# Convolution kernel row: DFT product and state vector B off TensorE, spread through DRAM

## What was changed

B and the inverse DFT are no longer TensorE products. B: each partition holds a row of Vc (real and imaginary part) and all of Bp; GpSimd multiplies and halves the sum down in 5 steps, and one more adds the last two. Inverse DFT: GpSimd's four coefficients per partition are stored to DRAM as one row of 512 and read back to all 128 partitions; VectorE multiplies the DFT table (now 128 x 4 x 512, before 128 x 4 x 256) by that row in four operations, and reduces it along the last axis, so that each partition holds 4 elements of K. They are stored to DRAM as one row, copied to 128 rows by a DMA from DRAM to DRAM, and read back shifted as before. The two PSUM uses and ScalarE's two copies are gone.

```diff
-KAPPA_AT, KROW_AT = (5, "gate"), (6, "down")
+KAPPA_AT = (5, "gate")
+K_PRODUCTS_AT, K_SUMS_AT = (7, "gate"), (7, "up")
...
-    uses = [("fold", f) for f in FOLD_FIRST] + [("B",)]
+    uses = [("fold", f) for f in FOLD_FIRST]
...
-        dft_sb = put("dft_sb", [P, 4, D // 2])
-        even_odd = put("even_odd", [P, 2, D // 2])
-        vc_sb = put("vc_sb", [P, P])
-        krow = put("krow", [P, P + D])
+        dft_sb = put("dft_sb", [P, K_PARTS, D])
+        vc_sb = put("vc_sb", [P, 2, NS])
+        bprod = put("bprod", [P, 2, NS])
+        zeros = put("zeros", [1, P])
...
@@ ScalarE @@
-                        if first and (j, place) == KROW_AT:
-                            act.wait_ge(krow_ready, 1)
-                            nc.scalar.copy(even_odd[:, :, :],
-                                           sp[SPARE[("krow",)][0]][:, :].rearrange("p (a t) -> p a t", a=2)) \
-                                .then_inc(krow_copied, 1)
...
-            act.wait_ge(b_ready, 1)
-            nc.scalar.copy(bvec[:, :], sp[SPARE[("B",)][0]][:, 0:2]).then_inc(b_copied, 1)
...
@@ VectorE, in body, ahead of hidden_lo @@
+                        if first and (j, place) == K_PRODUCTS_AT:
+                            dve.wait_ge(dft_in, 16)
+                            dve.wait_ge(coef_row_in, 16)
+                            for h in range(K_PARTS):
+                                nc.vector.tensor_tensor(dft_sb[:, h, :], dft_sb[:, h, :], coef_row[:, :], ALU.mult) \
+                                    .then_inc(k_products, 1)
+                        if first and (j, place) == K_SUMS_AT:
+                            dve.wait_ge(k_products, K_PARTS)
+                            nc.vector.tensor_reduce(kcol[:, :], dft_sb[:, :, :], AXIS.X, ALU.add).then_inc(k_summed, 1)
...
@@ TensorE @@
-                bankt = take(0, ("B",), True)
-                pe.wait_ge(bvec_in, 32)
-                pe.matmul(bankt[:, 0:2], vc_sb[:, :], bp_sb[:, :], start=True, stop=True).then_inc(b_ready, 1)
...
-                if (j, place) == KROW_AT:
-                    bankt = take(0, ("krow",), True)
-                    pe.wait_ge(dft_in, 16)
-                    pe.wait_ge(coef_ready, 2)
-                    for c in range(4):
-                        half = slice(c // 2 * (D // 2), (c // 2 + 1) * (D // 2))
-                        mm = pe.matmul(bankt[:, half], coef[:, c:c + 1].to_broadcast([P, P]), dft_sb[:, c, :],
-                                       start=(c % 2 == 0), stop=(c % 2 == 1))
-                    mm.then_inc(krow_ready, 1)
...
@@ GpSimd @@
-            pool.wait_ge(b_copied, 1)
+            pool.wait_ge(bvec_in, 32)
+            for c in range(2):
+                then(tt(bprod[:, c, :], vc_sb[:, c, :], bp_sb[:, :], ALU.mult))
+            n = NS // 2
+            while n > 1:
+                then(tt(bprod[:, :, 0:n], bprod[:, :, 0:n], bprod[:, :, n:2 * n], ALU.add))
+                n //= 2
+            then(tt(bvec[:, :], bprod[:, :, 0], bprod[:, :, 1], ALU.add))
...
-            pool.wait_ge(krow_copied, 1)
-
-            then(tt(krow[:, P:P + D // 2], even_odd[:, 0, :], even_odd[:, 1, :], ALU.add))
-            then(tt(krow[:, P + D - 1:P + D // 2 - 1:-1], even_odd[:, 0, :], even_odd[:, 1, :], ALU.subtract))
-            tt(krow[:, P:P + 1], krow[:, P:P + 1], scal[:, 0:1], ALU.add).then_inc(krow_done, 1)
-            pool.wait_ge(krow_done, 1)
-            pool.dma_start(k_dram[:, :], krow[:, :]).then_inc(k_stored, 16)
-            pool.wait_ge(k_stored, 16)
-
-            shifted = bass.AP(tensor=k_dram, offset=P, ap=[[P + D - 1, P], [1, D]])
-            pool.dma_start(tz[:, :], shifted).then_inc(tz_in, 16)
+            pool.wait_ge(coef_ready, 2)
+            pool.dma_start(coef_dram[:].rearrange("(e p c) -> p e c", e=2, c=2), coef[:, :].rearrange("p (e c) -> p e c", e=2)) \
+                .then_inc(coef_stored, 16)
+            then(nc.gpsimd.memset(zeros[:, :], 0.0))
+            pool.dma_start(k_row[:, 0:P], zeros[:, :]).then_inc(k_stored, 16)
+            pool.wait_ge(coef_stored, 16)
+            pool.dma_start(coef_row[:, :], coef_dram[:].rearrange("(a l) -> a l", a=1).to_broadcast([P, D])) \
+                .then_inc(coef_row_in, 16)
             pool.wait_ge(xn_ready, RT)
             rows_rstd(1, 0)
             rows_rstd(1, 2)
+
+
+            pool.wait_ge(k_summed, 1)
+            tt(kcol[0:1, 0:1], kcol[0:1, 0:1], scal[0:1, 0:1], ALU.add).then_inc(k_done, 1)
+            pool.wait_ge(k_done, 1)
+            pool.dma_start(k_row[0, P:P + D].rearrange("(p h) -> p h", h=K_PARTS), kcol[:, :]).then_inc(k_stored, 16)
+            pool.wait_ge(k_stored, 2 * 16)
+            pool.dma_start(k_dram[:, :], k_row[:, :].to_broadcast([P, P + D])).then_inc(k_spread, 16)
+            pool.wait_ge(k_spread, 16)
+            shifted = bass.AP(tensor=k_dram, offset=P, ap=[[P + D - 1, P], [1, D]])
+            pool.dma_start(tz[:, :], shifted).then_inc(tz_in, 16)
             pool.wait_ge(tz_hi, 1)
```

More of the change, by code:

```diff
@@ L27 @@
 ACT = mybir.ActivationFunctionType
+AXIS = mybir.AxisListType
 F32 = mybir.dt.float32
@@ L179 @@
 RECIPROCAL_AT = [(2, "down"), (3, "down")]
-KAPPA_AT, KROW_AT = (5, "gate"), (6, "down")
+KAPPA_AT = (5, "gate")
+K_PRODUCTS_AT, K_SUMS_AT = (7, "gate"), (7, "up")
 TOEPLITZ_AT = (9, "up")
+K_PARTS = D // P
 def spare_uses():
-    uses = [("fold", f) for f in FOLD_FIRST] + [("B",)]
+    uses = [("fold", f) for f in FOLD_FIRST]
     for j in range(HT):
@@ L192, in spare_uses @@
                 uses.append(("kappa",))
-            if (j, place) == KROW_AT:
-                uses.append(("krow",))
     return uses
@@ L235, in s4_constants @@
     lanes = np.concatenate([cosc, mask, sign, powers, np.eye(P)], axis=1).astype(np.float32)
-    t = np.arange(L // 2) + 0.5
+    t = np.arange(L) + 0.5
     lc, ls = lane, np.where(lane == 0, L // 2, lane)
@@ L239, in s4_constants @@
     sin_rows = -np.sin(2 * np.pi * ((ls[:, None] * t[None, :]) % L) / L) / L
-    dft = np.concatenate([cos_rows, sin_rows]).reshape(4, P, L // 2).transpose(1, 0, 2).astype(np.float32)
+    dft = np.stack([cos_rows, sin_rows]).reshape(2, 2, P, P, K_PARTS).transpose(3, 4, 0, 2, 1).reshape(P, K_PARTS, L).astype(np.float32)
     return trig, lanes, np.ascontiguousarray(dft)
@@ L279, in build @@
         scales = put("scales", [P, 2, RT])
-        bp_sb = put("bp_sb", [P, 2])
+        bp_sb = put("bp_sb", [P, NS])
         scal = put("scal", [P, 2])
@@ L289, in build @@
         coef = put("coef", [P, 4])
+        kcol = put("kcol", [P, K_PARTS])
         assert base + top[0] <= nc.sbuf_usable_end
@@ L294, in build @@
         raw = at("raw", [P, 6, BLK], xt_off + 2 * DC * BLK * 4)
+        coef_row = at("coef_row", [P, D], xt_off + (2 * DC + 6) * BLK * 4)
         lr = at("lora_first", [P, LORA_FIRST], W13_AT[1, 7])
@@ L322, in build @@
         rows_1 = at("rows_1", [P, RT, D], W13_AT[1, rows_tile])
+        k_row = nc.dram_tensor("k_row", [1, P + D], F32, kind="Internal")
         k_dram = nc.dram_tensor("k_scratch", [P, P + D], F32, kind="Internal")
+        coef_dram = nc.dram_tensor("coef_scratch", [D], F32, kind="Internal")
         scales_dram = nc.dram_tensor("scales_scratch", [2, BLK], F32, kind="Internal")
@@ L376, in build @@
             sem, ("small_ready", "den_ready", "mag_ready", "inv_ready", "res_ready"))
[L377 to L380, removed]
+        v_ready, kappa_ready, kappa_copied, coef_ready = map(sem, ("v_ready", "kappa_ready", "kappa_copied", "coef_ready"))
+        coef_stored, coef_row_in = sem("coef_stored"), sem("coef_row_in")
+        k_products, k_summed, k_done, k_spread = map(sem, ("k_products", "k_summed", "k_done", "k_spread"))
+        tz_hi, tz_lo = sem("tz_hi"), sem("tz_lo")
         s4_step = sem("s4_step")
@@ L529, in _ @@
             sync.dma_start(scal[:, :], s4_scalars.to_broadcast([P, 2])).then_inc(s4_in, 16)
-            sync.dma_start(bp_sb[:, :], s4_bp).then_inc(bvec_in, 16)
-            sync.dma_start(vc_sb[:, :], s4_vc).then_inc(bvec_in, 16)
+            sync.dma_start(bp_sb[:, :], s4_bp.to_broadcast([P, NS])).then_inc(bvec_in, 16)
+            sync.dma_start(vc_sb[:, :, :], s4_vc).then_inc(bvec_in, 16)
             sync.wait_ge(spread_lo, 1)
@@ L671, in body @@
                             act.sem_inc(spare_free[SPARE[("kappa",)][0]], 1)
-                        if first and (j, place) == KROW_AT:
-                            act.wait_ge(krow_ready, 1)
-                            nc.scalar.copy(even_odd[:, :, :],
-                                           sp[SPARE[("krow",)][0]][:, :].rearrange("p (a t) -> p a t", a=2)) \
-                                .then_inc(krow_copied, 1)
-                            act.wait_ge(krow_copied, 1)
-                            act.sem_inc(spare_free[SPARE[("krow",)][0]], 1)
                         if first and (j, place) == TOEPLITZ_AT:
@@ L710, in _ @@
             hidden(0, 0)
-            act.wait_ge(b_ready, 1)
```

(23 more changed lines are left out.)

## The computation

```python
# x: (2, 1024, 512), 512 wide rows, all float32
xn = layernorm(x)
# S4 convolution along the 512 columns: one kernel K for all rows
B = Vc @ Bp                                   # 64 complex values
denom = g[:, None] - Lambda[None, :]          # g: 512 frequencies
cauchy = lambda v: (v[None, :] / denom).sum(-1)
k00, k01 = cauchy(Ct.conj() * B), cauchy(Ct.conj() * p)
k10, k11 = cauchy(q.conj() * B), cauchy(q.conj() * p)
at_roots = c * (k00 - k01 * (1.0 / (1.0 + k11)) * k10)
K = ifft(at_roots, 512).real                  # 512 numbers
s = causal_convolution(xn, K) + D[0] * xn
# SwiGLU feed forward, 512 -> 1376 -> 512, each weight with a LoRA part of rank 16
g = silu(w2'(silu(w1' xn) * (w3' xn)))
return x + s * g
```

## Baseline

| | |
|---|---|
| measured time, median of 3 (lowest to highest) | 411.89 us (411.68 to 412.15) |
| the profiled execution's own time | 412.15 us |
| its span in the trace | 410.4 us |
| TensorE (PE) busy | 405.3 us, 99% |
| VectorE (DVE) busy | 164.9 us, 40% |
| ScalarE (ACT) busy | 107.1 us, 26% |
| GpSimd (POOL) busy | 66.8 us, 16% |
| chain that ended last: PE, DVE, DMA | 91%, 4%, 2% |
| all waits of PE that the trace shows | 1.0, 0.4 and 0.4 us, all before 36 us |

### Its profile

The page is one execution under the profiler, slowest core; times in us unless marked ns, Lnnn a source line. Parts: engine busy times, 40 slices in busy tenths (PEclk is TensorE's granted clock), DMA queues, the critical chain, the costliest instruction groups (busy, mean ns, idle before and its releaser), DMA issues.

```text
span 410.4 us, 5012 instructions
## 1 busy us (share of the span) xinstructions
PE 405.3 (99%) x1860; PEld 338.6 (83%) x1860; DVE 164.9 (40%) x259; ACT 107.1 (26%) x176; POOL 66.8 (16%) x130
## 2 busy tenths in 40 slices
PE   8999999999999999999999999999999999999996
PEld 8988888888888888888888888888888888888885
DVE  5777775654693321232244222132334212211125
ACT  7554333322441111122221111212222111111122
POOL 6227627330700114000000101400000000000000
PEclk9999999999999999999999999999999999999999
DMA  8663943220516101000006101000002000000002
GB/s 274 161 218 101 306 133 80 82 90 20 153 52 206 51 2 52 2 0 0 0 29 215 66 0 52 0 0 0 0 0 102 2 0 0 2 0 0 2 0 102
DMA packets 14338, 26.20 MB, mean 64 GB/s; under 512 B 2560, under 2 KB 4608, under 8 KB 14320
## 3 DMA queue, kind: packets, MB, share of 16 engines
q1 hardware_dynamic: 13872, 24.85, 18.9%
q0 software_dynamic: 160, 0.59, 0.4%
q10 hardware_dynamic: 288, 0.52, 0.3%
HBM read 20.33 MB, written 4.53 MB: 61 GB/s over the span
## 4 chain that ended last, share of the span: by engine, by line
PE 91%; DVE 4%; DMA 2%; issue 1%; ACT 1%; SPq 0%; POOL 0%; DVEq 0%; POOLq 0%
PE h L936 19%; PE h L935 19%; PE h L934 19%; PE f L935 10%; PE f L934 10%; PE f L936 10%; PE h L957 2%; DMA trig_sb<-trig_dram 2%; PE h L965 1%; PE spare L921 1%; DVE raw L732 1%; DVE w L747 1%; PE spare L936 1%; PE spare L935 1%; PE spare L934 1%
## 5 line engine op out<-in xcount | busy, mean ns | idle before, releaser
L934 PE MATMUL h<-xt,w 128*128 (+2 forms) x340 | 131.5, 387 | 0.0
L935 PE MATMUL h<-xt,w 128*128 (+2 forms) x340 | 131.1, 386 | 0.0
L936 PE MATMUL h<-xt,w 128*128 (+2 forms) x340 | 131.1, 386 | 0.0
L936 PEld LDWEIGHTS h<-xt,w 128*128 128x128 f32 x340 | 63.9, 188 | 12.8
L935 PEld LDWEIGHTS h<-xt,w 128*128 128x128 f32 x340 | 63.9, 188 | 12.7
L934 PEld LDWEIGHTS h<-xt,w 128*128 128x128 f32 x340 | 63.9, 188 | 12.6
L796 DVE TENSOR_TENSOR g<-g,h 128x512 f32<-128x512 f32 x40 | 27.5, 688 | 111.1 <-PE h L936 110.9
L801 DVE TENSOR_TENSOR ghl<-g,ghl 128x512 fp32r<-128x512 f32 x44 | 31.6, 719 | 92.5 <-ACT ghl L625 92.5
L934 PE MATMUL f<-ghl,w2f 128*128 128x512 f32 x176 | 68.6, 390 | 0.0
L625 ACT CAST ghl<-g 128x512 fp32r<-128x512 f32 x44 | 27.3, 621 | 157.9 <-PE f L936 144.7
L935 PE MATMUL f<-ghl,w2f 128*128 128x512 f32 x176 | 68.6, 389 | 0.0
(11 more groups left out here) (131 smaller groups left out, 306.2 us busy)
## 6 DMA issues: line engine op xcount, KB each, us to landing
raw<-w_dram SPq DMA_DIRECT2D x28, 256.0 KB, 3.4
xres<-xT_dram SPq DMA_DIRECT2D x4, 1024.0 KB, 7.2
outT_dram<-xres SPq DMA_DIRECT2D x15, 256.0 KB, 2.4
rows_next<-x_dram SPq DMA_DIRECT2D x4, 512.0 KB, 3.6
scale_rows<-scales_scratch SPq DMA_DIRECT2D x3, 512.0 KB, 4.1
rows<-x_dram SPq DMA_DIRECT2D x2, 512.0 KB, 6.8
raw<-w_dram SPq DMA_DIRECT2D x4, 224.0 KB, 2.4
lora_stack<-lora_spread_split SPq DMA_DIRECT2D x3, 204.0 KB, 3.7
```

What stands on the lines that cost most here:

```text
L934: pe.matmul(out, w[1], m[0], start=start, stop=False)
L935: pe.matmul(out, w[0], m[1], start=False, stop=False)
L936: return pe.matmul(out, w[0], m[0], start=False, stop=stop)
```

## Expected

TensorE, busy for 99% of the span, was taken to bound the kernel; about 1.9 us leaving its stream, with no new waits, gave 410.0 us, with 8 chances in 10 between 409.3 and 411.0 us.

## Measured

About level: a run takes 0.16% less time than it did.

The kernel takes 411.30 us after the change, median of 22 runs (410.67 to 411.99), against 411.98 us before, median of 22 runs (411.51 to 412.41). The ratio is 0.9984, with a 95% interval of 0.9977 to 0.9990. It is faster by about 0.7 us, where 1.9 us were forecast; the range of 409.3 to 411.0 us missed it by 0.3 us. A change of less than 0.2%, as measured here, had been given 8 chances in 100.

What follows compares the result with a forecast made beforehand.

Steps and rivals of the forecast that it cites:

- What leaves TensorE is worth 1.9 us: End of tile 6: DFT product 1.54 us, B some 0.15 us, the matmul behind another 0.2 us; together about 1.9 us.
- VectorE's new operations: Tile 7: four multiplies of about 0.6 us each and a reduction of 2.2 to 2.7 us, on an engine with room.
- that is tight but holds: Tile 7: low split near 87.4 us and fold bank free by about 89.3 us serve a down product near 89.6 us.
- The coefficient row: Two DMAs of about 3 us after 72.1 us; there by 79 us, before VectorE wants it near 80.6 us.
- The row K's three DMAs: About 3 us each; the Toeplitz matrix lands near 97 us and ScalarE takes it at about 102 us.
- The named way to a slower kernel: Tiles 7 and 8: half-speed reduction or late coefficient row; TensorE waits 2 to 4 us, about 412.8 us; slower: 0.08.

## Afterwards

### Why the prediction was wrong in size and right in direction

- **The main cause.** The change saves TensorE 1.9 us, and about 1.2 us of it are given back, because VectorE's 4.8 us of new work (the four products and the reduction for the row K) delay the low split of tile 7's down weights, for which TensorE then has to wait. With the four products and nearly all of the reduction left out, the kernel took 410.0 us where the kernel before, run beside it, took 411.9 us; with them it takes 411.3 us against 412.0 us. In the trace TensorE stands still for 0.84 us before the first down product of tile 7 and loses 1.08 us between its neighbours there, where the kernel before shows no wait.
- **What leaves TensorE is worth 1.9 us: held.** Without VectorE's work the time fell from 411.9 us to 410.0 us. The DFT product was counted as 1.54 us and 0.2 us in the matmul behind it; in the profiled executions, the stretch from a fold product at 71 us to one at 102 us, which holds it and not B, was 1.74 us shorter without it (30.86 us to 29.12 us). B was counted as 0.15 us; with B alone moved the kernel took 411.73 us beside 411.87 us, too small to be told from nothing.
- **VectorE's new operations: sized well.** Four multiplies were forecast at about 0.6 us each and took 2.50 us together; the reduction was forecast at 2.2 to 2.7 us and took 2.29 us. The Trainium skill, page "VectorE: DVE Perf Modes", section "The perf-mode tier table", puts a float32 `tensor_tensor` of 2048 elements at 2293 ns and has `tensor_reduce` run in the same 1x mode; the trace's 2286 ns for the reduction agrees. The gate multiply started at 82.64 us (forecast 83.2) and the low split of the hidden tile at 86.75 us (forecast 87.4); both are early by the 0.6 us that this execution was ahead already at 71 us.
- **The step that failed: "that is tight but holds".** The forecast of 410.0 us takes 1.9 us off the 411.9 us and puts new waits of TensorE at nothing. It held VectorE's new times against three needs of TensorE: the gate multiply, the low split of the hidden tile, and a free fold bank. It left out the fourth, the low split of the down weights of tile 7, the other input of the very down product that it timed. The description of the kernel before has all weights split two tiles ahead of their use. That holds for most gate and up weights; by the kernel's code down weights are folded only in the tile they belong to, and TensorE multiplies by them at the end of the next one, and the gate weights of tiles 9 and 10 are both needed at tile 9. The trace of the kernel before had the number: that split ended at 89.42 us and its use began at 91.37 us, 1.95 us of slack. TensorE came 2.38 us earlier at that place and the split 0.59 us later, so the slack turned into a shortage of 2.38 + 0.59 - 1.95 = 1.02 us. The trace shows a wait of 0.84 us and 1.08 us lost there in all, and 0.15 us more until the end of that down product (2.89 us instead of 2.74 us).
- **The coefficient row: 1 us later than forecast, nearly without effect.** It was forecast to be there by 79 us, with two DMAs of about 3 us each. They took 4.1 and 3.8 us and the row landed at about 80.0 us, just when VectorE came to it. With products that don't wait for it, VectorE started them about 0.1 us sooner behind its add, the kernel took 411.16 us, and the wait of TensorE stayed at 0.84 us.
- **The row K's three DMAs: right in effect, wrong in size.** They were forecast at about 3 us each, with the Toeplitz matrix there near 97 us. They took 1.7, 5.0 and 4.9 us, and the matrix landed near 100 us. That was still early: ScalarE took it at 102.14 us without waiting.
- **The named way to a slower kernel was the right kind of failure with the wrong trigger.** The forecast had folds and splits come late in tiles 7 and 8 and cost TensorE 2 to 4 us, but only if the reduction ran at half speed or the coefficient row came several microseconds late. Neither happened; the assumed speeds were enough for a loss of 1.2 us. And more work in VectorE does cost TensorE in full: with the reduction done twice, TensorE waited 2.31 us longer for 2.29 us of extra work.
- **The place was not the fault alone.** With the reduction moved to the next tile, the wait for the down weights went and one of 0.91 us came for a gate weight part of tile 10; the kernel took 411.88 us, and the Toeplitz matrix then came 0.44 us late for ScalarE as well. With one low split moved to the idle GpSimd the kernel took 411.77 us, since the multiplies beside it grew from 2.50 us to 3.45 us. Neither of these two places has room for the work; whether another division of it would fit wasn't tried.

### What to carry to other kernels

When work leaves the engine that bounds the kernel, that engine comes earlier to everything behind it, and every slack behind it shrinks by the amount saved. So list all producers that feed it in the next tiles, with end and first use of each, and take from each slack both the saving and the new work put ahead of it; the smallest result is what is lost. The receiving engine's share of idle time (here 60% over the span) says nothing about this: with the new work it had almost no gap from 80.2 to 88.6 us, where it also prepares weights.

### What the runs showed of the hardware that was not expected

- **A pause can cost more than itself.** With 3.15 us of waits, two short matmuls between them, the granted clock fell from 1.00 to 0.50, its 1.2 GHz level, and cost another 1.4 us in the profiled execution; with 0.84 us of wait it stayed at 1.00. The Trainium skill, page "TensorE: Matmul & The Clock Gate", section "Part 1: The HAM clock gate (the "warmup" mystery)", has the same two levels.
- **Two-input operations of VectorE slow down beside GpSimd.** Four 128x512 multiplies grew from 2.50 us to 3.45 us when one GpSimd subtraction of 1.60 us ran beside them.
- **A copy from DRAM to DRAM is slow to land.** The row's copy to 128 rows (320 KB) landed 5.0 us after its issue in the trace of the change, and 4.0 to 4.8 us in the other kernels that have it; the kernel before stored as many bytes from SBUF in 2.7 us.
